# A low-rank conditioned layer: weight halves loaded beside x, side data in one piece, two units opening their own PSUM banks, group 14 stored by units

**Trace summary.** How to read it: one execution, slowest core, us unless ns; L and a number is a source line. 1 busy time by engine, 2 the same in 40 slices (tenths; PEclk the granted TensorE clock), 3 DMA queues, 4 the chain that set the end, 5 groups by cost and what they waited for, 6 DMA issues and landing times.

```text
span 72.4 us, 1760 instructions
## 1 busy us (share of the span) xinstructions
PE 67.0 (92%) x715; PEld 50.3 (70%) x715; DVE 46.4 (64%) x70; ACT 51.1 (71%) x88; POOL 8.9 (12%) x24
## 2 busy tenths in 40 slices
PE   3999899999999999999999999999999999999900
PEld 1316486778768887778687886888788868878800
DVE  3229771839995589375965399258937596574830
ACT  0758999056997899189937996589928992775520
POOL 3004100840004000400022000400040002200000
PEclk9999999999999999999999999999999999999999
DMA  0999999999999999999999899727060707037494
GB/s 0 227 392 371 377 368 397 421 404 424 413 399 421 409 425 418 413 435 402 336 360 309 347 343 370 286 79 276 34 256 0 285 14 290 0 161 290 186 383 140
DMA packets 7063, 21.47 MB, mean 297 GB/s; under 512 B 784, under 2 KB 2448, under 8 KB 7056
## 3 DMA queue, kind: packets, MB, share of 16 engines
q1 hardware_dynamic: 6768, 21.11, 76.1%
q10 hardware_dynamic: 288, 0.26, 1.0%
HBM read 12.98 MB, written 8.39 MB: 295 GB/s over the span
## 4 chain that ended last, share of the span: by engine, by line
PE 84%; DMA 6%; SPq 2%; ACT 2%; issue 1%; DVE 1%; ACTq 0%
PE py L340 60%; PE py L412 12%; PE pz L395 11%; DMA raw<-packed 6%; SPq L137 2%; ACT py L219 1%; ACT x_hi L206 1%; SPq L145 1%; DVE raw L294 1%; ACT py L226 1%; ACTq L218 0%
## 5 line engine op out<-in xcount | busy, mean ns | idle before, releaser
L294 DVE TENSOR_TENSOR raw<-py,raw 128x512 f32<-128x512 f32 (+1 forms) x33 | 20.8, 669 | 9.1 <-ACT py L226 9.0
L340 PE MATMUL py<-x_hi,w_hi 128*128 128x512 f32 (+1 forms) x64 | 26.2, 410 | 0.4 <-ACT py L219 0.4
L226 ACT ACTIVATE py<-py 128x512 f32<-128x512 f32 (+1 forms) x33 | 17.5, 559 | 10.5 <-PE py L412 8.8
L340 PE MATMUL py<-x_lo,w_hi 128*128 128x512 f32 (+1 forms) x64 | 24.8, 387 | 0.0
L340 PE MATMUL py<-x_hi,w_lo 128*128 128x512 f32 (+1 forms) x64 | 24.5, 383 | 0.0
L275 DVE TENSOR_TENSOR x_lo<-raw,x_hi 128x1024 fp32r<-128x1024 f32 x12 | 14.6, 1220 | 5.5 <-ACT x_hi L211 5.5
L219 ACT COPY py<-bias 128x512 f32<-128x512 f32 (+1 forms) x31 | 16.7, 571 | 1.8 <-DVE raw L294 1.8
L340 PEld LDWEIGHTS py<-x_hi,w_hi 128*128 128x128 f32 x64 | 12.0, 188 | 4.6 <-ACT py L219 1.0
L211 ACT CAST x_hi<-raw 128x1024 fp32r<-128x1024 f32 x12 | 12.5, 1043 | 2.5 <-DMA raw<-packed 2.5
L340 PEld LDWEIGHTS py<-x_hi,w_lo 128*128 128x128 f32 x64 | 12.0, 188 | 2.7 <-issue 0.2
L340 PEld LDWEIGHTS py<-x_lo,w_hi 128*128 128x128 f32 x64 | 12.0, 188 | 2.1
(11 more groups left out here) (18 smaller groups left out, 9.2 us busy)
## 6 DMA issues: line engine op xcount, KB each, us to landing
raw<-packed SPq DMA_DIRECT2D x12, 768.0 KB, 8.4
outT<-raw SPq DMA_DIRECT2D x15, 512.0 KB, 5.1
raw<-packed SPq DMA_DIRECT2D x8, 256.0 KB, 4.5
raw<-packed SPq DMA_DIRECT2D x8, 128.0 KB, 4.8
w_raw<-wT ACTq DMA_DIRECT2D x2, 128.0 KB, 3.9
outT<-raw SPq DMA_DIRECT2D x1, 256.0 KB, 2.4
outT<-raw SPq DMA_DIRECT2D x2, 128.0 KB, 2.4
cond_fc<-bias_in SPq DMA_DIRECT2D x1, 129.0 KB, 4.2
```

The source lines that it names most:

```text
L226: nc.scalar.activation(y_of(u), y_of(u), ACT.Gelu).then_inc(gelu_done, 1)
L294: nc.vector.tensor_tensor(x, y_of(u), x, ALU.add).then_inc(added, 1)
L340: return nc.tensor.matmul(y_of(u), w[:, c, o * P:(o + 1) * P], x[g % XR][:, c * BANK + lo:c * BANK + hi], start=u < LATE_BIAS and (n, c) = ...
```

**Starting point.**

| what | before |
|---|---|
| median of 3 runs | 74.5 us (74.22 to 74.73) |
| profiled execution: its own time / its span | 74.39 / 72.4 us |
| granted TensorE clock over the span | 0.999 |
| busy: PE / PEld / DVE / ACT / POOL | 67.0 / 50.3 / 46.4 / 51.1 / 8.9 us |
| chain that ended last | PE 84%, DMA 6%, SPq 2%, ACT 2% |
| DMA | 21.47 MB in 7063 packets, mean 297 GB/s |

**Reference program.**

```python
# x 128x64x256, u and v the same array (128, 1, 256, 16), b 128x256, W 256x256, all float32
z1 = jnp.einsum('bfi,bir->bfr', x, v[:, 0]) / 256
z  = jnp.einsum('bfr,bor->bfo', z1, u[:, 0]) / 16
y  = jnp.einsum('bfi,oi->bfo', x, W) + fc_bias + z + b
return x + jax.nn.gelu(y, approximate=False)
```

**Patch.** The host lays group 0 out as [x half 0, W half 0, x half 1, W half 1, v, u], so that each transfer of an x half of group 0 brings a weight half with it, and `w_raw` is no tile of its own any more. In groups 0 to 3, v and u are one piece, "side"; in groups 2 and 3, x is one piece too. The order of the early loads changes with that. The two banks of units 0 and 1 are no longer cleared by matmuls of zeros; their first matmul starts them. Group 14, like group 15, is stored unit by unit.

```diff
-PIECES = {"x0": (0, BANK), "x1": (BANK, BANK), "v": (X_LEN, V_LEN), "u": (X_LEN + V_LEN, U_LEN)}
+WHOLE = G - 2
+def x_at(g, c):
+    return c * (BANK + (D if g == 0 else 0))
+def side_at(g):
+    return X_LEN + (C * D if g == 0 else 0)
+def pieces(g):
+    if g >= EARLY:
+        return {"all": (0, IN_LEN)}
+    side = {"side": (side_at(g), V_LEN + U_LEN)}
+    if g < 2:
+        return {"x0": (0, side_at(g) // C), "x1": (side_at(g) // C, side_at(g) // C), **side}
+    return {"x": (0, X_LEN), **side}
...
+        def w_raw(c, lo=0, hi=D):
+            at = x_at(0, c) + BANK
+            return raw[0][:, at + lo:at + hi]
...
             for g, piece in ((0, "x0"), (0, "x1"), (1, "x0")):
                 load_piece(g, piece)
             sp.dma_start(cond_fc[:, :], bias_in).then_inc(bias_landed, 16)
-            for g, piece in ((1, "x1"), (0, "v"), (1, "v")):
+            for g, piece in ((1, "x1"), (2, "x"), (0, "side"), (1, "side"), (3, "x"), (2, "side"), (3, "side")):
                 load_piece(g, piece)
-            for g in (2, 3):
-                load_piece(g, "x0")
-                load_piece(g, "x1")
-            for piece in ("u", "v"):
-                for g in ((0, 1) if piece == "u" else (2, 3)):
-                    load_piece(g, piece)
-            for g in (2, 3):
-                load_piece(g, "u")
...
-            for g in range(G - AHEAD, LAST):
+            for g in range(G - AHEAD, WHOLE):
                 store(g)
-            for u in range(2 * LAST, UNITS):
+            for u in range(2 * WHOLE, UNITS):
                 unit, lo, hi = unit_of(u)
                 at = unit % 2 * BANK
                 sp.wait_ge(added, u + 1)
-                sp.dma_start(out[LAST, :, at + lo:at + hi], x_unit(unit, lo, hi)).then_inc(part_stored, 16)
+                sp.dma_start(out[unit // C, :, at + lo:at + hi], x_unit(unit, lo, hi)).then_inc(part_stored, 16)
...
         def _(act):
-            for c in range(C):
-                act.dma_start(w_raw[:, c, :], wT[:, c, :]).then_inc(w_landed[c], 16)
...
             def split_w(c):
-                act.wait_ge(w_landed[c], 16)
-                nc.scalar.copy(w_hi[:, c, :], w_raw[:, c, :]).then_inc(w_hi_ready, 1)
+                act.wait_ge(landed[0][f"x{c}"], 16)
+                nc.scalar.copy(w_hi[:, c, :], w_raw(c)).then_inc(w_hi_ready, 1)
...
-                    act.wait_ge(opened, BANKS)
+                    act.wait_ge(opened, BANKS - LATE_BIAS)
...
             pe.wait_ge(zeros_ready, 1)
-            for n in range(BANKS):
+            for n in range(LATE_BIAS, BANKS):
                 nc.tensor.matmul(py[n][:, :], zeros[:, 0:P], zeros[:, :], start=True, stop=True).then_inc(opened, 1)
```

More of the change, by code:

```diff
@@ L42, in unit_of, with low_rank_layer @@
     return UNITS - 2, (u - UNITS + 2) * BANK // 2, (u - UNITS + 3) * BANK // 2
-def low_rank_layer(nc, packed, wT, bias_in, out):
+def low_rank_layer(nc, first, packed, bias_in, out):
     with ExitStack() as ctx:
@@ L54, in sem @@
             return ctx.enter_context(nc.semaphore(name))
-        raw = [sb(f"raw{g}", [P, IN_LEN], F32) for g in range(G)]
-        w_raw = sb("w_raw", [P, C, D], F32)
+        raw = [sb(f"raw{g}", [P, side_at(g) + V_LEN + U_LEN], F32) for g in range(G)]
         w_hi = sb("w_hi", [P, C, D], F32R)
@@ L73, in low_rank_layer @@
         py = [psum(f"py{s}", [P, BANK]) for s in range(BANKS)]
-        landed = [{piece: sem(f"landed_{piece}_{g}") for piece in (PIECES if g < EARLY else ("all",))}
-                  for g in range(G)]
-        w_landed = [sem(f"w_landed{c}") for c in range(C)]
+        landed = [{piece: sem(f"landed_{piece}_{g}") for piece in pieces(g)} for g in range(G)]
         bias_landed = sem("bias_landed")
@@ L105, in x_unit @@
         def x_unit(u, lo=0, hi=BANK):
-            return raw[u // 2][:, u % 2 * BANK + lo:u % 2 * BANK + hi]
+            at = x_at(u // 2, u % 2)
+            return raw[u // 2][:, at + lo:at + hi]
+        def w_raw(c, lo=0, hi=D):
+            at = x_at(0, c) + BANK
+            return raw[0][:, at + lo:at + hi]
         def v_of(g, c, pair):
-            at = X_LEN + (c * PAIRS + pair) * PR
+            at = side_at(g) + (c * PAIRS + pair) * PR
             return raw[g][:, at:at + PR]
         def u_of(k, tile, layer):
-            at = X_LEN + V_LEN + layer % 2 * P
+            at = side_at(2 * k + layer // 2) + V_LEN + layer % 2 * P
             return raw[2 * k + layer // 2][PR * tile:PR * (tile + 1), at:at + P]
@@ L135, in load_piece @@
             def load_piece(g, piece):
-                at, n = PIECES[piece]
-                sp.dma_start(raw[g][:, at:at + n], packed[g, :, at:at + n]).then_inc(landed[g][piece], 16)
+                at, n = pieces(g)[piece]
+                source = packed[g - 1, :, at:at + n] if g else first[:, at:at + n]
+                sp.dma_start(raw[g][:, at:at + n], source).then_inc(landed[g][piece], 16)
             def store(g):
                 sp.wait_ge(added, 2 * (g + 1))
-                sp.dma_start(out[g], x_of(g)).then_inc(stored[g % 2], 16)
+                if g == 0:
+                    sp.dma_start(out[0].rearrange("p (c n) -> p c n", c=C),
+                                 raw[0][:, 0:side_at(0)].rearrange("p (c n) -> p c n", c=C)[:, :, 0:BANK]) \
+                        .then_inc(stored[0], 16)
+                else:
+                    sp.dma_start(out[g], x_of(g)).then_inc(stored[g % 2], 16)
             for g, piece in ((0, "x0"), (0, "x1"), (1, "x0")):
@@ L145, in _ @@
             sp.dma_start(cond_fc[:, :], bias_in).then_inc(bias_landed, 16)
-            for g, piece in ((1, "x1"), (0, "v"), (1, "v")):
+            for g, piece in ((1, "x1"), (2, "x"), (0, "side"), (1, "side"), (3, "x"), (2, "side"), (3, "side")):
                 load_piece(g, piece)
-            for g in (2, 3):
-                load_piece(g, "x0")
-                load_piece(g, "x1")
-            for piece in ("u", "v"):
-                for g in ((0, 1) if piece == "u" else (2, 3)):
-                    load_piece(g, piece)
-            for g in (2, 3):
-                load_piece(g, "u")
             for g in range(EARLY, G):
-                sp.dma_start(raw[g][:, :], packed[g]).then_inc(landed[g]["all"], 16)
+                load_piece(g, "all")
                 if g >= AHEAD:
                     store(g - AHEAD)
-            for g in range(G - AHEAD, LAST):
+            for g in range(G - AHEAD, WHOLE):
                 store(g)
-            for u in range(2 * LAST, UNITS):
+            for u in range(2 * WHOLE, UNITS):
                 unit, lo, hi = unit_of(u)
@@ L165, in _ @@
                 sp.wait_ge(added, u + 1)
-                sp.dma_start(out[LAST, :, at + lo:at + hi], x_unit(unit, lo, hi)).then_inc(part_stored, 16)
-            sp.wait_ge(stored[0], 16 * (G // 2))
-            sp.wait_ge(stored[1], 16 * (G // 2 - 1))
-            sp.wait_ge(part_stored, 16 * (UNITS - 2 * LAST))
+                sp.dma_start(out[unit // C, :, at + lo:at + hi], x_unit(unit, lo, hi)).then_inc(part_stored, 16)
+            sp.wait_ge(stored[0], 16 * (WHOLE // 2))
+            sp.wait_ge(stored[1], 16 * (WHOLE // 2))
+            sp.wait_ge(part_stored, 16 * (UNITS - 2 * WHOLE))
         @block.gpsimd
@@ L200, in split_w @@
             def split_w(c):
-                act.wait_ge(w_landed[c], 16)
-                nc.scalar.copy(w_hi[:, c, :], w_raw[:, c, :]).then_inc(w_hi_ready, 1)
+                act.wait_ge(landed[0][f"x{c}"], 16)
+                nc.scalar.copy(w_hi[:, c, :], w_raw(c)).then_inc(w_hi_ready, 1)
             def split_x_unit(u):
-                act.wait_ge(landed[u // 2][f"x{u % 2}"], 16)
+                act.wait_ge(landed[u // 2]["x" if u >= 4 else f"x{u % 2}"], 16)
                 nc.scalar.copy(x_hi[u // 2 % XR][:, u % 2 * BANK:(u % 2 + 1) * BANK], x_unit(u)).then_inc(x_hi_ready, 1)
@@ L263, in split_w @@
                 dve.wait_ge(w_hi_ready, c + 1)
-                nc.vector.tensor_tensor(w_lo[:, c, :], w_raw[:, c, :], f32(w_hi[:, c, :]),
+                nc.vector.tensor_tensor(w_lo[:, c, :], w_raw(c), f32(w_hi[:, c, :]),
                                         ALU.subtract).then_inc(w_lo_ready, 1)
@@ L352, in first_unit @@
                 for c in range(C):
-                    pe.wait_ge(w_landed[c], 16)
                     pe.wait_ge(landed[0][f"x{c}"], 16)
-                    nc.tensor.matmul(y_of(0), w_raw[:, c, 0:P], x_unit(c), start=c == 0, stop=False,
+                    nc.tensor.matmul(y_of(0), w_raw(c, 0, P), x_unit(c), start=c == 0, stop=False,
                                      skip_group_check=True)
@@ L385, in ranks @@
                 for g in (2 * k, 2 * k + 1):
-                    for piece in (("x0", "x1", "v") if g < EARLY else ("all",)):
+                    for piece in pieces(g):
                         pe.wait_ge(landed[g][piece], 16)
@@ L393, in ranks @@
                             g, pair = 2 * k + tile % 2, tile // 2 * 2 + layer
```

(13 more changed lines are left out.)

**Effect.** New time over old: 1.0078, so slower.

| what | before | after |
|---|---|---|
| median of 21 runs | 74.39 us (73.95 to 75.01) | 75.29 us (74.51 to 77.69) |
| ratio after / before | | 1.0078, 95% interval 1.0046 to 1.011 |
| profiled execution: its own time / its span | 74.39 / 72.4 us | 75.75 / 74.0 us |
| busy PE | 67.0 us | 68.6 us |
| chain that ended last | PE 84%, DMA 6% | PE 90%, DMA 5% |

The kernel is slower, by 0.5 to 1.1% by the ratio.

A forecast was written before the change was run, and what follows sets the result against it. TensorE was taken to bound the kernel from 8.27 us on, leaving only the front and the end to gain. 74.5 - 0.1 (front) - 0.55 (end) gave about 73.85 us, range 73.3 to 75.0.

The forecast's parts named there:

- TensorE bounds the kernel, and only the front and the end can move the time: Whole kernel: TensorE hardly waits from 8.27 us, so only unit 2's start and what follows the last matmul count.
- The two missing opening matmuls cost nothing in the sum: Front: starting the first unit earlier brings nothing by itself; the sum held no term for the shorter opening.
- its sentence against itself: Front: five openings end at about 3.4 us; if TensorE stays at 1.2 GHz, unit 2 up to 2 us late, 75.9 us.
- the likeliest case: Whole kernel time: chances given were faster by over 1% 0.41, within 1% 0.44, slower 0.15.
- The seed of unit 2, the bias in its bank, waits for the bias input cond_fc, which lands no later since as many bytes stand ahead of it; 0.1 us gained.: Front: fewer, longer pieces may land cond_fc earlier; 0.1 us allowed, capped by TensorE's 0.36 us idle before unit 2.
- Group 14 stored by units gains 0.55 us.: End: first unit's 256 KB leave 0.64 us earlier, 0.65 us less queue; last pieces' issue limits gain to about 0.55 us.

**Why the prediction was wrong.**

The prediction said 73.85 us, faster, and the kernel took 75.29 against 74.39, with a ratio of 1.0078 (1.0046 to 1.011). The main cause is the start of unit 2, the third tile of 512 columns and the first work behind which TensorE hardly waits: 10.2 to 10.6 us in three traces of the change, 8.27 before. In these traces TensorE was at its 1.2 GHz level through unit 0 and half or more of unit 1, because two of the seven matmuls of zeros that open the kernel were gone. Taking only those two out of the kernel before made it 75.94 us in place of 74.28; putting them back into the changed kernel brought unit 1's matmuls from 0.43 to 0.23 us apart and unit 2 to 9.52.

- **TensorE bounds the kernel, and only the front and the end can move the time.** Right. From unit 2's start to the end of the span the ten traces of the kernels tried here hold 63.5 to 64.1 us, most of the spread being that of the end; the loss is all in front of it.
- **The two missing opening matmuls cost nothing in the sum.** The step that failed most. The prediction gave the right mechanism in its sentence against itself (TensorE stays at 1.2 GHz behind an idle microsecond, unit 2 up to 2 us late), but left it out of the sum and put the likeliest case on the other side. TensorE idled 1.01 us behind the five openings and unit 2 came 2.2 us late. The price shows in rows: unit 0's four matmul records took 2.10 us before and 3.78 now, and unit 1's matmuls start 0.43 us apart in place of 0.23.
- **The seed of unit 2, the bias in its bank, waits for the bias input cond_fc, which lands no later since as many bytes stand ahead of it; 0.1 us gained.** Failed twice. First, cond_fc was not what the seed waited for last. ScalarE casts the second half of x of group 1 ahead of the seed, and that half lands behind cond_fc; the chain of the kernel before runs through it (start, length, what):

```profile
2.66 4.43 DMA raw<-packed
...
7.11 0.44 ACT x_hi L206
...
7.63 0.59 ACT py L219
...
8.27 3.01 PE py L340 x12
```

The bias was ready at 7.50 us; in eight of the ten traces the seed begins 0.52 to 0.53 us behind the start of this cast. So an earlier cond_fc alone would have gained next to nothing. Second, cond_fc did land later, at 7.2 to 7.7 us in the four traces with the weights riding with x, against 6.4 to 6.8 in five of the six with them on ScalarE's queue and 7.9 in the sixth. The bytes are the same, the rate is not: from 1.8 to 7.0 us the queues carried 1.43 to 1.53 MB in the four, and 1.68 to 1.72 MB in all six. The second weight half was there at 6.1 to 6.4 us in place of 5.3 to 5.5. The half of x that the seed waits for is less clear: its cast began at 7.8 to 8.3 us with the weights riding, at 7.1 to 7.5 in four of the six others, but at 8.5 in the remaining two. In times, the changed kernel with seven openings and the weights still riding took 74.71 us (1.0056 of before, 1.0015 to 1.0096); with seven openings and the weights on ScalarE's queue 74.20 (0.9951, 0.9904 to 0.9998). In the change this cost lies mostly under the other, since unit 2 waits for the later of its seed, about 8.9 us, and of TensorE, 10.49.

- **Group 14 stored by units gains 0.55 us.** The mechanism was right, the size was not. Group 14 leaves the queue earlier, but in the kernel before with this alone the stretch behind the last add fell only from 2.80 to 2.51 us, and the time from 74.28 to 74.15 (ratio 0.9977, 0.9942 to 1.0012, which holds no change). The last store can't be issued before the last add, and 1.6 us of its wait remained of 1.9; so only about 0.3 us had been queue. In the change the stretch is 2.31 us, near the forecast, but by luck: the other 0.2 us came from elsewhere. Among the traces with these stores it is there in all four without weights on ScalarE's queue and in none of the four with them. Why, no run tells.

Three things limit how far the loss can be split. First, the moment at which the clock rose differed from execution to execution. In two traces of the change with its weights on ScalarE's queue the spacing fell at 9.58 us and only behind 10.19. The Trainium skill, "TensorE: Matmul & The Clock Gate", Part 1 on the clock gate, says that the same kernel may meet the rise sooner or later in different runs; these two traces agree. The price of the two matmuls was no constant either: 1.66 us in the kernel before, but 0.6 us between the versions with the weights on ScalarE's queue when both ran on one chip (74.79 with five openings, 74.20 with seven). Second, the three traces of the change are of executions of 75.4 to 75.8 us; the fastest took 74.5, and none like it was traced. With the 63.5 us behind unit 2's start, its span of 72.8 us puts unit 2 at about 9.3, an estimate. Third, by ratios alone seven openings (1.0056) don't stand clear of the change (1.0078 and 1.0115); the traces part them, 9.52 with a wait for the seed against 10.2 to 10.6 with none.

Still open: whether the two matmuls counted as work done or by closing the idle microsecond. No run kept the five and closed the gap. Nor is it shown whether the early rate fell because one queue carried everything, or because the pieces had another shape; the two went together.

**What to carry to other kernels.**

Matmuls that look idle at the start of a kernel may be what brings TensorE to 2.4 GHz: before one takes some away, price the first real matmuls at the spacing of the opening, and check whether they lie on the path that sets the end. Read that level from the start-to-start time of equal matmuls. Of several inputs that a step waits for, find the one that ends the wait last before counting a gain from another. Equal bytes ahead of a load don't mean equal landing; and splitting the store ahead of the last one can win only what the queue still holds ahead of the last, here 0.3 of 2.8 us.

**What the runs showed of the hardware.**

- The granted clock read 1.00 from 4.4 to 10.2 us while matmuls of 512 columns started 0.43 us apart, and 1.00 afterwards at 0.23 apart. The Trainium skill, "TensorE: Matmul & The Clock Gate", under "Wait — 56ns, not 53.3ns?", has 426.7 and 215.7 ns for these two spacings; the traces agree within their rounding for the slow one and show 0.23 us for the fast one.
- Seven openings are no guarantee: with them the spacing was 0.23 us from 6.6 us on in the kernel before, and only at about 7.7 us in one execution of the version with seven openings and the weights on ScalarE's queue, which began unit 2 at 8.90.
- The two weight halves on ScalarE's queue, beside SyncE's loads, went with about 16% more bytes by 7.0 us (1.68 to 1.72 against 1.43 to 1.53 MB). SyncE's own queue carried 1.42 to 1.46 MB in the six traces with them there, so the weights' 0.26 MB came on top. "DMA: Bandwidth & Descriptors" of the Trainium skill, under "Issuing engines are not separate DMA queues", says that transfers started by several engines run on the same 16 DMA engines and that only issue time is saved. These runs show a difference that issue time does not account for: by 3.6 us SyncE had issued nearly 2 MB of the change's loads (two of 384 KB, then 256, 129, 256 and 512 KB), more than the 1.53 MB carried by 7.0. But the transfers' shape changed along with the queue, so the cause is not shown.
